# Second expert layer: input stage and routing as one stage, mean of squares from the variance, one-hot rows by pairs of tiles

## The edit

The two stages become one, `dense_routing_phase`, with no barrier between them. Constants and the experts' second weights (`wd`) are loaded by the same queue; the weights come behind the stores of the rows. The mean of squares of a normalised tile is worked out from the variance, var / (var + EPS) + EPS, where ScalarE squared every tile; VectorE normalises tile t + 2 after it has scaled tile t, and GpSimd adds each normalised tile to `h` by itself. The logits of 16 tiles are gathered in one bank of PSUM and copied at once. The one-hot rows are made for two tiles at a time by three VectorE operations and one on GpSimd, in a ring of three pairs that lies over `xn` and `tn`; before, VectorE and GpSimd took every other tile with one operation for each pick, and ScalarE multiplied each by the weight. The table of experts by tile (`cmp`, `te`) is made behind the one-hot rows.

```diff
-def moe1_input_phase(nc, h, ident, m, lg):
+def dense_routing_phase(nc, h, ident, m, comb, te, idcols, tocols, wcols, wd):
...
+        room = sb("room", [RT, 2 * T * D])
+        xn, tn = (room[:, n * T * D:(n + 1) * T * D].rearrange("p (t d) -> p t d", t=T) for n in range(2))
...
+        PAIRS, HOT_P, HOT_T = (T + 1) // 2, 2 * K * ETILE, 2 * K * 2 * M
+        HOTS = 2 * T * D // (HOT_P + HOT_T)
...
+            for dst, name in ((desc, "desc"), (real, "real"), (padslot, "padslot"), (iot, "tile_no"), (tri, "tri"),
+                              (count, "count"), (tok, "tok")):
+                sp.dma_start(dst[:], m.A[name]).then_inc(c_in, 16)
             for t in range(T):
                 sp.wait_ge(rows_ready, t + 1)
-                sp.dma_start(m.rows[t], tn[:, t, :]).then_inc(stored, 16)
-            sp.wait_ge(stored, 16 * T)
+                sp.dma_start(m.rows[t], tn[:, t]).then_inc(rows_out, 16)
+            sp.dma_start(wd[:], m.A["down"]).then_inc(wd_in, 16)
...
         @block.gpsimd
         def _(pool):
-            pool.wait_ge(xn_ready, T)
-            nc.gpsimd.tensor_tensor(h[:], h[:], xn[:], ALU.add).then_inc(h_done, 1)
+            G.memset(ones[:], 1.0).then_inc(ones_set, 1)
+            for t in range(T):
+                pool.wait_ge(xn_ready, t + 1)
+                G.tensor_tensor(h[:, t], h[:, t], xn[:, t], ALU.add).then_inc(h_done, 1)
+            for g in range(PAIRS):
+                pool.wait_ge(hot_ready, g + 1)
+                G.tensor_tensor(hot_t(g)[:, :, :, 1], hot_t(g)[:, :, :, 0], of_pair(ratio, g, M), ALU.mult).then_inc(hot_w, 1)
...
         @block.vector
-            norm.statistics(nc, dve, own, h)
-            for t in range(T):
-                norm.scale_tile(nc, t, h, xn[:, t, :]).then_inc(xn_ready, 1)
-            dve.wait_ge(own_s, T)
-            V.tensor_scalar(rr[:, 0], ss[:], 1.0 / D, EPS, ALU.mult, ALU.add).then_inc(ms_ready, 1)
+            own(V.reciprocal(rstd, rstd))
+            own(V.tensor_tensor(rr[:, 0], v, rstd, ALU.mult))
+            own(V.tensor_tensor(rr[:, 0], rr[:, 0], rstd, ALU.mult))
+            V.tensor_scalar(rr[:, 0], rr[:, 0], EPS, None, ALU.add).then_inc(ms_ready, 1)
+            normalised(0)
+            normalised(1)
             dve.wait_ge(rms_ready, 1)
             own(V.reciprocal(rr[:, 1], rr[:, 1]))
             for t in range(T):
-                V.scalar_tensor_tensor(tn[:, t, :], xn[:, t, :], rr[:, 1, t:t + 1], scale_row[:],
-                                       ALU.mult, ALU.mult).then_inc(rows_ready, 1)
-                if t >= 2:
-                    logits(t - 2)
-            for t in range(T - 2, T):
-                logits(t)
+                dve.wait_ge(xn_ready, t + 1)
+                V.scalar_tensor_tensor(tn[:, t], xn[:, t], rr[:, 1, t:t + 1], scale_row[:], ALU.mult, ALU.mult).then_inc(rows_ready, 1)
+                if t + 2 < T:
+                    normalised(t + 2)
+            dve.wait_ge(c_in, 16 * 7)
+            dve.wait_ge(lg_ps, FULL)
+            V.tensor_tensor(lg[:, 0:FULL], plog[0:RT, 0, :].rearrange("p (t e) -> p t e", e=E),
+                            gb[:].unsqueeze(1).to_broadcast([RT, FULL, E]), ALU.add)
...
-            own(V.tensor_tensor(cmp, end[0:1].unsqueeze(1).to_broadcast([1, M, E]),
-                                iot[:].unsqueeze(2).to_broadcast([1, M, E]), ALU.is_le))
-            own(V.tensor_reduce(tef[:], cmp, AX.X, ALU.add))
...
-            for t in range(0, NT, 2):
-                w = min(2, NT - t)
-                V.tensor_tensor(hot_p[:, t:t + w], count[:].unsqueeze(1).unsqueeze(1).to_broadcast([TS, w, K, ETILE]),
-                                part_f[:, t:t + w].unsqueeze(3).to_broadcast([TS, w, K, ETILE]), ALU.is_equal)
-                for k in range(K):
-                    last = hot_tile(V, t, k)
-                last.then_inc(hot_even, 1)
+            dve.wait_ge(rows_out, 16 * T)
+            dve.wait_ge(h_done, T)
+            dve.wait_ge(xt_ps, T)
+            for g in range(PAIRS):
+                free(dve, pair_ps, g - HOTS + 1)
+                own(V.tensor_tensor(hot_t(g)[:, :, :, 0], counting(g, M), of_pair(tile_f, g, M), ALU.is_equal))
+                V.tensor_tensor(hot_t(g)[:, :, :, 0], hot_t(g)[:, :, :, 0], of_pair(tok, g, M), ALU.mult)
+                V.tensor_tensor(hot_p(g), counting(g, ETILE), of_pair(part_f, g, ETILE), ALU.is_equal).then_inc(hot_ready, 1)
+            own(V.tensor_tensor(cmp[:], end[0:1].unsqueeze(1).to_broadcast([1, M, E]),
+                                iot[:].unsqueeze(2).to_broadcast([1, M, E]), ALU.is_le))
+            own(V.tensor_reduce(tef[:], cmp[:], AX.X, ALU.add))
...
         @block.scalar
-            for t in range(T):
-                act.wait_ge(xn_ready, t + 1)
-                free(act, own_s, t)
-                nc.scalar.activation(sq[:], xn[:, t, :], ACT.Square, accum_out=ss[:, t:t + 1]).then_inc(own_s, 1)
...
-            for t in range(NT):
-                act.wait_ge(hot_odd if t % 2 else hot_even, t // 2 + 1)
-                for k in range(K):
-                    last = nc.scalar.activation(hot_t[:, t, k, 1], hot_t[:, t, k, 0], ACT.Copy, scale=ratio[:, t, k:k + 1])
-                last.then_inc(hot_w, 1)
...
         @block.tensor
-            for t in range(NT):
-                pe.wait_ge(hot_even, t // 2 + 1)
-                pe.wait_ge(hot_w, t + 1)
+            for g in range(PAIRS):
+                pe.wait_ge(hot_ready, g + 1)
+                pe.wait_ge(hot_w, g + 1)
...
+                last.then_inc(pair_ps, 1)
```

More of the change, by code:

```diff
@@ L1031, in _ @@
                         places(g)
-def moe1_input_phase(nc, h, ident, m, lg):
-    E, T = m.E, m.NT
-    with Phase(nc, "mi1") as ph:
+def dense_routing_phase(nc, h, ident, m, comb, te, idcols, tocols, wcols, wd):
+    E, K, M, T = m.E, m.K, m.M, m.NT
+    FULL = T - 1
+    with Phase(nc, "md") as ph:
         sb, sem = ph.sb, ph.sem
-        xn, tn = sb("xn", [RT, T, D]), sb("tn", [RT, T, D])
+        room = sb("room", [RT, 2 * T * D])
+        xn, tn = (room[:, n * T * D:(n + 1) * T * D].rearrange("p (t d) -> p t d", t=T) for n in range(2))
@@ L1041, in moe1_input_phase @@
         xT = [sb(f"xT{q}", [P, KC, RT]) for q in range(2)]
         gw, scale_row, gb = sb("gw", [P, KC, E]), sb("scale_row", [RT, D]), sb("gb", [RT, E])
[L1043 to L1047, removed]
@@ L1048, in moe1_input_phase @@
-        ms_ready, rms_ready, h_done, stored = (sem(n) for n in ("ms_ready", "rms_ready", "h_done", "stored"))
-        block = ph.block()
+        st, ln, rr = sb("st", [RT, T, 6]), sb("ln", [RT, 6, T]), sb("rr", [RT, 2, T])
+        lg, work, tmp = sb("lg", [RT, T, E]), sb("work", [RT, T, E]), sb("tmp", [RT, T, E])
+        oh = sb("oh", [RT, K, T, E])
+        sel, top, wts = sb("sel", [RT, T]), sb("top", [RT, T, K]), sb("wts", [RT, T, K])
+        ex, ssum, ratio = sb("ex", [RT, T, K]), sb("ssum", [RT, T]), sb("ratio", [RT, T, K])
@@ new lines, in dense_routing_phase @@
+        mask, cum = sb("mask", [RT, T, E]), [sb("cum0", [RT, T, E]), sb("cum1", [RT, T, E])]
+        rank, slot = sb("rank", [RT, T, E]), sb("slot", [RT, T, K])
+        tile_f, part_f, tile_i = sb("tile_f", [RT, T, K]), sb("part_f", [RT, T, K]), sb("tile_i", [RT, T, K], I32)
+        lost, past = sb("lost", [ETILE, M]), [sb(f"past{k}", [ETILE, M]) for k in range(K - 1)]
+        place, token = sb("place", [ETILE, M]), sb("token", [ETILE, M])
+        count, tok = sb("count", [RT, ETILE]), sb("tok", [RT, T, K])
@@ new lines, in dense_routing_phase @@
+        e5, ti = sb("e5", [RT, 5, E]), sb("ti", [RT, E], I32)
+        tef, cmp = sb("tef", [1, M]), sb("cmp", [1, M, E])
+        desc, real, padslot = sb("desc", [RT, E]), sb("real", [RT, T]), sb("padslot", [RT, T, K])
+        iot = sb("iot", [1, M])
+        tri, ones = sb("tri", [RT, RT]), sb("ones", [RT, RT])
+        pt, plog, rest, prank = [ph.ps(f"pt{q}") for q in range(2)], ph.ps("plog"), ph.ps("rest"), ph.ps("prank", 2)
+        plast, pc, pid = rest[0:RT, 0, 0:E], rest[0:RT, 0, 2 * E:3 * E], rest[:, 0, 4 * E:4 * E + 2 * M]
@@ new lines, in dense_routing_phase @@
+        w_in, c_in, wd_in, own_v = (sem(n) for n in ("w_in", "c_in", "wd_in", "own_v"))
+        var_ready, std_ready, ms_ready, rms_ready = (sem(n) for n in ("var_ready", "std_ready", "ms_ready", "rms_ready"))
+        xn_ready, h_done, rows_ready, rows_out, xt_ps, xt_ready, lg_ps = (sem(n) for n in (
+            "xn_ready", "h_done", "rows_ready", "rows_out", "xt_ps", "xt_ready", "lg_ps"))
+        ones_set, mask_ready, shifted, ex_ready, rank_ps, hot_ready, hot_w, pair_ps = (sem(n) for n in (
+            "ones_set", "mask_ready", "shifted", "ex_ready", "rank_ps", "hot_ready", "hot_w", "pair_ps"))
@@ new lines, in dense_routing_phase, with width, hot_p, hot_t @@
+        block = ph.block()
+        PAIRS, HOT_P, HOT_T = (T + 1) // 2, 2 * K * ETILE, 2 * K * 2 * M
+        HOTS = 2 * T * D // (HOT_P + HOT_T)
+        def width(g):
+            return min(2, T - 2 * g)
```

(175 more changed lines are left out.)

154 lines of the change are left out of this document (removed).

## The computation

```python
def _L1_ffn_ref(x, norm_scale, gate_w, gate_b, w1, b1, w2, b2):
    t = _rmsnorm(x, norm_scale)              # x * rsqrt(mean(x * x) + 1e-5) * scale
    g = t @ gate_w.T + gate_b
    tf = t.reshape(-1, H); gf = g.reshape(-1, E)
    vals, idx = jax.lax.top_k(gf, K)         # K = 4 of E = 32
    w = jax.nn.softmax(vals, axis=-1)
    combine = jnp.zeros((T, E)).at[jnp.arange(T)[:, None], idx].add(w)
    h1 = jnp.einsum('th,efh->tef', tf, w1) + b1
    hw = _swiglu(h1) * combine[:, :, None]
    out = jnp.einsum('tef,ehf->th', hw, w2) + combine @ b2
    return x + out.reshape(B, S, H)
h = h + _L1_ffn_ref(_layernorm(h, axis=-1), ...)
```

## Baseline

| What | Before |
| --- | --- |
| median of 3 runs | 1793.09 us (1791.04 to 1796.81) |
| profiled execution, its own time | 1791.99 us |
| span of that execution | 1790.2 us |
| busy, TensorE (PE) | 1346.8 us, 75% |
| busy, VectorE (DVE) | 1057.0 us, 59% |
| busy, ScalarE (ACT) | 651.3 us, 36% |
| busy, GpSimd (POOL) | 608.8 us, 34% |
| mean granted TensorE clock | 0.869 |

### One profiled run, no edit

The page is one execution under the profiler, slowest core; times in us unless marked ns, Lnnn a source line. Parts: engine busy times, 40 slices in busy tenths (PEclk is TensorE's granted clock), DMA queues, the critical chain, the costliest instruction groups (busy, mean ns, idle before and its releaser), DMA issues. The chain is left out here.

```text
span 1790.2 us, 38045 instructions
## 1 busy us (share of the span) xinstructions
PE 1346.8 (75%) x13394; PEld 1153.8 (64%) x13395; DVE 1057.0 (59%) x3299; ACT 651.3 (36%) x1582; POOL 608.8 (34%) x642
## 2 busy tenths in 40 slices
PE   0338698699999991979665359999843479999984
PEld 0338566688699991768554247777733369999972
DVE  8992444585233432923899437777246836666656
ACT  0010233242144441335776236666221233444430
POOL 5460000153267761237000102110120457777750
PEclk9998799599799995989888579999855689999995
DMA  1000000400178876521465864553005037888747
GB/s 52 1 1 1 18 1 0 175 1 1 58 225 259 259 240 131 160 66 28 185 268 235 287 196 149 163 166 125 1 19 228 0 120 254 257 259 260 237 124 237
DMA packets 126457, 243.74 MB, mean 136 GB/s; under 512 B 22049, under 2 KB 95289, under 8 KB 124019
## 3 DMA queue, kind: packets, MB, share of 16 engines
q1 hardware_dynamic: 110586, 211.54, 37.0%
q0 software_dynamic: 15360, 29.54, 4.7%
q10 hardware_dynamic: 376, 0.88, 0.2%
HBM read 184.22 MB, written 70.11 MB: 142 GB/s over the span
## 5 line engine op out<-in xcount | busy, mean ns | idle before, releaser
L1433 POOL DMA_INDIRECT ex_xg<-moe_rows,moe_idcols x160 | 172.2, 1076 | 106.0 <-ACT ex_y L1530 64.5
L1926 PE MATMUL bi_ps<-positions,bi_spread 64*32 64x128 f32 x4128 | 142.4, 293 | 61.6 <-ACT bi_spread L1936 46.7
L1439 POOL DMA_INDIRECT moe_picked<-ex_y,moe_tocols x160 | 162.6, 1016 | 61.4 <-issue 46.6
L1926 PEld LDWEIGHTS bi_ps<-positions,bi_spread 64*32 64x32 f32 x4128 | 122.4, 116 | 81.7 <-ACT bi_spread L1936 57.0
L1468 PE MATMUL ex_pg<-ex_xT,ex_w 128*128 128x128 f32 x1280 | 171.6, 278 | 0.0
L1468 PE MATMUL ex_pl<-ex_xT,ex_w 128*128 128x128 f32 x1280 | 170.3, 276 | 0.0
L1480 PE MATMUL ex_py<-moe_wd,ex_mid 128*128 x640 | 164.8, 380 | 1.2 <-DVE ex_mid L1583 0.7
L1468 PEld LDWEIGHTS ex_pg<-ex_xT,ex_w 128*128 128x128 f32 x1280 | 158.2, 194 | 0.2
L1468 PEld LDWEIGHTS ex_pl<-ex_xT,ex_w 128*128 128x128 f32 x1280 | 157.1, 193 | 0.0
L2355 ACT ACTIVATE a_pr<-a_sc,a_nm 128x257 f32<-128x257 f32 x256 | 115.6, 500 | 102.2 <-DVE a_nm L2311 102.0
L412 PE MATMUL s_ps<-s_x,s_q 64*64 64x32 f32 x1024 | 66.4, 311 | 105.0 <-DVEq L360 103.6
(11 more groups left out here) (436 smaller groups left out, 2739.0 us busy)
## 6 DMA issues: line engine op xcount, KB each, us to landing
ex_w<-in_m_w SPq DMA_DIRECT2D x160, 515.0 KB, 4.7
a_bt<-attn_bias SPq DMA_DIRECT2D x64, 516.0 KB, 5.8
attn_bias<-bi_T SPq DMA_DIRECT2D x14, 2322.0 KB
out_yg<-moe_picked SPq DMA_DIRECT2D x32, 256.0 KB, 4.5
pj_yg<-moe_picked SPq DMA_DIRECT2D x24, 240.0 KB, 6.5
moe_wd<-in_m_down SPq DMA_DIRECT2D x1, 3840.0 KB
ex_xg<-moe_rows,moe_idcols POOLq DMA_INDIRECT x160
moe_picked<-ex_y,moe_tocols POOLq DMA_INDIRECT x160, 4.1
```

Of the source, the lines that this page charges most:

```text
L1433: nc.gpsimd.indirect_dma_start(xg[t % R][:], None, m.table, bass.IndirectOffsetOnAxis(idcols[:, t:t + 1], 0), bounds_check=m.NTOK - 1, oob ...
L1439: nc.gpsimd.indirect_dma_start(m.picked, bass.IndirectOffsetOnAxis(tocols[:, t:t + 1], 0), y[t % RY][:], None, bounds_check=m.K * m.NTOK - ...
L1926: last = nc.tensor.matmul(ps[s % 4][g * MB:(g + 1) * MB, i // 3, (i % 3) * NBK:(i % 3 + 1) * NBK], spread[s % 2][rw, c, i], pos[rw, table, ...
```

## Timing with the edit

New time over old: 0.9906, so faster.

The changed kernel takes 1777.06 us (median of 4 runs, 1775.72 to 1779.13) beside 1794.34 us for the kernel before (4 runs in the same comparison): a ratio of 0.9906, with a 95% interval of 0.9885 to 0.9926. That is 17 us less.

The account below looks back on a forecast made before the run. The longest chain, mostly VectorE's, was taken to bound the stretch from statistics to lists: 18 us gained by the start of picking, 21 to 23 us with routing, experts simply starting sooner. Forecast 1771 us, range 1763 to 1780.

Parts of the forecast that it names:

- The first scaled row 13 us sooner: Input stage: mean square from the variance and tiles scaled as normalised start the first scaled row at 1323.4 instead of 1336.49.
- TensorE's pace then stays: Input stage, first scaled row to last logits: still 21.3 us, no gain allowed, as GpSimd's per-tile additions share VectorE's loop.
- The wait of 5.37 us for the constants goes: Before picking: routing constants load early, so VectorE's wait of 5.37 us for them disappears.
- picking starts 18 us sooner: End of the input stage: picking was to start near 1345.5 instead of 1363.37.
- The table moves behind the one-hot rows: Routing: the tile table's comparison and reduction, 3.35 us and as much again, move later; one-hot rows start 25 us sooner.
- The one-hot rows of a pair of tiles cost VectorE 3.4 us: One-hot loop: a pair's 2,560 elements cost VectorE 3.4 us, eight and a half pairs 29 us.
- Meanwhile: One-hot loop: GpSimd multiplies by the weights and TensorE accumulates while VectorE makes the rows, 3.4 us a pair.
- The price by elements: One-hot loop: VectorE's cost reckoned at 0.72 us per 544 elements, giving 3.4 us a pair.
- Routing adds 3 to 5 us to the gain: Picking to the lists: raises the gain from 18 us at the start of picking to 21 to 23 us in all.
- The way to slower: One-hot loop: GpSimd's multiplication costs 1.02 us per row, 8.2 us a pair, giving about 1806 us; chance of slower 0.04.

## Looking back

### Why the prediction held as a whole, and where a step of it failed

The main cause of the 17 us is the front of the layer, where VectorE no longer normalises all tiles and then waits for two other engines before it can scale the first row. That row comes 8.80 us after the start of the statistics, where it came after 22.86 us: 14.06 of the 16.07 us that the layer lost. Putting back the old order there alone (normalise everything, square on ScalarE, add on GpSimd in one piece) took the kernel from 1777.06 to 1790.23 us. Of these 13 us the GpSimd addition is worth about 4: moving it out of the way, with the old order otherwise kept, brought 1786.31 us. The remaining 9 belong to the squares and to normalising all tiles first. No run separates those two; in the traces the wait for the squares was 5.1 us, and the other 15 normalisations ahead of the first row some 4.9 us (5.58 for 17 tiles, 0.73 for two).

Point by point:

- *The first scaled row 13 us sooner, because the mean square comes from the variance, tiles are scaled as they are normalised, and the waits for the squares and for GpSimd's long addition go.* It held: 14.06 us.
- *TensorE's pace then stays; as GpSimd's additions share VectorE's loop, no gain is counted there.* It held: 21.3 us were forecast from the first row to the last logits, and the stretch up to the first pick took 21.94. GpSimd's additions do cost VectorE time, 0.81 us for a normalisation that took 0.33 us in a row of 17 before (5.58 / 17), but at 1.13 us a tile VectorE stays just ahead of TensorE's 1.17.
- *The wait of 5.37 us for the constants goes, and picking starts 18 us sooner.* It held: 19.0 us.
- *The table moves behind the one-hot rows, so these start 25 us sooner.* It held: 26.3 us. As VectorE's own work is the chain here, a table moved to its far end is paid there: 7 us in either place (in the changed kernel 1421.81 to 1428.92).
- *The one-hot rows of a pair of tiles cost VectorE 3.4 us, 29 us in all, while GpSimd multiplies by the weights meanwhile.* This is the step that failed. A pair cost 4.15 us and the loop over the pairs 34.84 us. "Meanwhile" was wrong: here GpSimd's multiplication of 768 elements and VectorE's operations on tensors in SBUF, the memory that both engines work on, waited for each other. The price by elements was even too high, as VectorE alone needs 3.0 us a pair; the stall of 1.15 us (2.11 − 0.96) in eight of nine pairs, 9.2 us in all, more than ate that up. With the multiplication on ScalarE the stall was gone, the loop took 27.4 us and the kernel 1770.9 us, close to the 1771 us that had been forecast for the change; with it on VectorE itself the kernel took 1776.54 us, so that GpSimd's help was worth nothing.
- *Routing adds 3 to 5 us to the gain.* It failed with that step: behind the first pick the layer took 2.9 us longer (26.3 − 19.0 = 7.3 us gained by the moved table; 18.38 + 20.86 before against 34.84 + 14.60 after, 10.2 us lost). The pairs alone, put into the kernel before, made it slower: 1796.76 us, 1.0023 of before (1.0008 to 1.0038). The 32.6 us of small GpSimd operations did go, and the wait of 12.86 us, but VectorE's loop grew by 16.5 us: 9.2 us of stall, and some 7 us of added work, as GpSimd had made the tile rows of every other tile before (8.5 pairs of 3.0 us are 25.5 us, against 18.38).
- *The way to slower, 8.2 us a pair for GpSimd's multiplication.* It did not happen: 2.12 us a pair, with the waiting in it.

So the sum came out within the range, 1777 against 1771 us, with the start of picking forecast to 1 us and the loop 6 us too short.

The profile before had the sign of this in it: an operation on 17 values that takes 4.35 us and ends when GpSimd's addition ends. I read it as a stall of that one place and did not carry it over to the loop. The Trainium skill, page "SBUF — State Buffer", section "Who interferes with whom", states it as a rule: VectorE and GpSimd share a pair of ports; a VectorE instruction with two inputs in SBUF contends with a GpSimd instruction that reads SBUF, and whichever comes second blocks. This case's traces agree for the wide operations, with 2.11 against 0.96 us for VectorE and 3.87 against 1.24 us for GpSimd; they show the waiting, and no run here shows that the ports are the reason. They show two things beside that. Operations with one tensor input were held up as well: the one on 17 values, and the normalisations (0.81 against 0.33 us). And GpSimd's small operations of the kernel before, 96 elements each, cost VectorE little: its two-input comparison of 1,024 elements took 1.21 us beside them and without them, and a product of 544 elements 0.83 against 0.72 us.

### What to carry to other kernels

Before a wide operation is handed from VectorE to GpSimd, look in the trace at what VectorE runs beside it: here operations with two tensor inputs and with one were held up by wide GpSimd operations. One multiplication of 768 elements a partition cost VectorE 1.15 us of stall on GpSimd and 0.99 us when VectorE did it itself, while on ScalarE it left VectorE's operations at their 0.96 us. Where one engine's work is the chain, reordering on that engine moves its time and saves none; what paid was to let it start without waiting: a mean square worked out from a variance that was there already, and constants loaded ahead. The tiny operation with a long time in the profile, 4.35 us on 17 values, was a wait, and the engine that ended together with it was the one waited for.

### What the runs showed of the hardware

- Wide GpSimd operations and VectorE's operations beside them held each other up, both ways. A 17-value VectorE operation took 4.43 us beside a GpSimd addition of 9.35 us and 0.18 us without it; a 256-element normalisation took 0.81 us beside GpSimd additions and 0.33 us each in a row of 17 with GpSimd idle; a 768-element product 2.11 and 0.96 us; a 384-element GpSimd multiplication 3.87 us beside a VectorE operation of 3.34 us and 1.24 us beside one of 0.71. Small GpSimd operations did far less: beside those of 96 elements VectorE's 1,024-element comparison stayed at 1.21 us and a 544-element product went from 0.72 to 0.83, while the GpSimd operations themselves took 1.31 us in the mean beside VectorE's loop and 0.67 us alone.
- ScalarE's work on the same rows did not slow VectorE: its eight operations of 96 elements (2.23 us a pair) ran beside VectorE's, which kept 0.96 us.
- TensorE came to the one-hot loop at a granted clock of 0.50, the lower of its two levels (1.2 of 2.4 GHz), after the picking, in which it had been busy for under 5 of 39 us. With ScalarE as the helper TensorE needed 3.46 us a pair at a mean clock of 0.75, then 2.84 us at 1.00, where VectorE needed 3.0; the loop's only wait of VectorE, 1.65 us, was for TensorE and fell into the slow stretch.
